# Spreading the reciprocal row sums of an attention kernel: from transposes on TensorE to a 32x32 turn on VectorE and a trip through DRAM

## The chip, the cores and the metric

One Trainium2 chip, one core. The metric is device time of the whole kernel in microseconds (us), one launch. The engines are named as in the profile: PE is TensorE (matmul), PEld its weight loads, DVE is VectorE, ACT is ScalarE, POOL is GpSimd, SP is the engine that issues nearly all DMAs. A "q" behind a name (SPq) means the engine's own queue, in which it issues and waits.

## What is computed

Cross attention with grouped heads, followed by an output projection, a residual and a layer norm. There are 8 batches of 512 query rows and 512 context rows, model width 1024, 32 query heads of 32 columns in 8 groups (one key and value head per group of 4 query heads).

```python
q = hidden_state @ Wq + bq            # 8 x 512 x 1024
k = encoder_hidden_state @ Wk + bk    # 8 x 512 x 256
v = encoder_hidden_state @ Wv + bv
scores = jnp.einsum('bkgld,bksd->bkgls', q, k) * scale + mask
attn = jax.nn.softmax(scores, axis=-1)
out = jnp.einsum('bkgls,bksd->bkgld', attn, v)
x = out.reshape(b, l, H) @ Wo + bo + hidden_state
return (x - mu) * jax.lax.rsqrt(var + EPS) * gamma + beta
```

All of it is float32. The division by the softmax sum is done last, on the output of a group: `o_sb = O_ps * (1 / sum)`. The change is about how the 1 / sum of each query row gets to the places where it is multiplied.

## The kernel before

**Work and order.** The program runs over 8 batches (t = 0 to 7) and in each over 8 groups (g), 64 groups in all, each some 25 us long. Every engine has one fixed list of steps. The lists come from a table of places (`PLACES`, one part each for the first batch, the second, the middle ones and the last): each step has a place in time, all steps are sorted by it, and each engine takes its own steps from the sorted list in that order. Places only set the order. On the chip an engine starts a step when the steps ahead of it on that engine are done and the semaphores that it waits for have been raised; SP, too, is such an engine, so a DMA that waits holds all DMAs behind it in the list.

**One group.** PE makes 16 scores (4 query blocks of 128 rows, st, by 4 heads, h; line 1942) into four banks of PSUM. DVE takes row minimum of the negated score (line 1768, called max here), ACT the exponential with its row sum (line 1666), which lands in one column of `sums` (128 partitions by 16 columns). DVE turns the 32x32 blocks of the probabilities (line 1784), and PE multiplies them with the values (line 1962, "pv") into banks 4 to 7. ACT copies these out (line 1679), and PE adds up the parts (line 1977, "sel") into bank 7, `O_ps`: 128 partitions (4 heads of 32 columns) by 512 query rows. DVE multiplies by the reciprocal sums into `o_sb` (line 1798, "norm"). In batches 0 to 6 SP stores `o_sb` to DRAM (line 1501) and loads it again one batch later for the output projection; in the last batch it is used at once. The pv of the next group waits for norm.

**The reciprocals before.** `sums` has the query rows on partitions, `O_ps` has them along its free axis. So DVE takes the reciprocal (line 1792, "recip"), POOL copies each of the 16 values of a partition 32 times into `o_sb` (line 1576, "spread"), PE turns the four 128x128 blocks of it into bank 6 (line 1990, "rbc"), and ACT copies the bank back into `o_sb` (line 1683, "rbc_out"), where norm reads it. `spread` waits until the store of the group before has left `o_sb`.

**Between the groups' steps** lie the projections: PE's matmuls of line 1881, in float32 split into a high and a low part (`w_hi` on ACT, line 1623; `w_lo` on POOL, line 1551). Their weights come through four slots, loaded by SP (lines 1421, 1428, 1433) as PE frees them. In batch 0 (and for part of batch 1) a weight half is four DMAs from the weight inputs; SP also copies the weights once, in 12 steps of four DMAs ("relay", line 1406), into a DRAM tensor from which later batches load a half with one DMA. Inputs are loaded with four DMAs a piece (`x_load`, line 1379), and the queries and keys of a group with six (`load_stack`, lines 1463 and 1464).

## Time and profile before

| | us |
|---|---|
| time of three runs | 1672.08, 1675.57, 1681.28 |
| median | 1675.57 |
| profiled execution: span from the first to the last instruction | 1673.9 |

The profiled execution's own time beside its span isn't given; the median of the runs lies 1.7 us over the span, and that is taken for what lies around the span. Busy time in the profile counts work of an engine, not its waiting or issuing; a PE matmul's end is modelled. A row of a group of instructions gives line, engine, operation, out<-in, shape, count, then busy us, mean ns of one, and the idle time of the engine just ahead of them with what ended it. A row of the time line gives start and duration in us, engine, line, operation, names, count (neighbours of one kind are merged), and in brackets the idle time before it.

### The profile page before, as it was taken

The page shows a single profiled execution, that of the slowest core. Times are in us where ns is not written, and L with a number is a line of the kernel's source. Part 1 is how long each engine was busy: PE and PEld are TensorE (multiplying, and loading weights), DVE is VectorE, ACT ScalarE, POOL GpSimd, SP SyncE. Part 2 cuts the span into 40 slices and gives each one's busy share as a digit, 9 for nine tenths or more (in the row PEclk, how much of TensorE's full clock was granted, in tenths as well). Part 3 has the DMA queues.
Part 4 walks back from the last instruction along what each step waited for, and adds up shares of the span by engine and source line. Part 5 has one row for each costly group of instructions (what it writes and reads, how often), then busy time and mean ns, then how long its engine had stood idle before and what let it go on. Part 6 is the DMA issues. An engine that isn't in the chain of part 4 may idle for free. (4 is left out here: it accounts for less than half of the span.)

```text
span 1673.9 us, 38272 instructions
## 1 busy us (share of the span) xinstructions
PE 1588.6 (95%) x14048; PEld 1105.9 (66%) x14048; DVE 1448.8 (87%) x2773; ACT 1372.5 (82%) x3186; POOL 936.8 (56%) x731
## 2 busy tenths in 40 slices
PE   4799889999999999999999999999999999999996
PEld 3565556676667766676677676677666777667664
DVE  4599889789888997899978899889998899887986
ACT  4588878769988798878988789887997879896794
POOL 6325524437745477534865359553694547856383
PEclk9899999999999999999999999999999999999998
DMA  9999885467884879748885579857788487885422
GB/s 213 224 240 220 210 223 179 110 175 181 249 245 129 186 190 271 225 117 186 228 266 174 153 177 239 268 165 162 188 253 258 131 186 193 263 263 141 106 89 101
DMA packets 357434, 325.52 MB, mean 194 GB/s; under 512 B 145792, under 2 KB 248192, under 8 KB 357248
## 3 DMA queue, kind: packets, MB, share of 16 engines
q1 hardware_dynamic: 353472, 322.55, 72.6%
q8 instruction: 111, 1.82, 0.5%
q10 hardware_dynamic: 3776, 0.54, 0.3%
q14 instruction: 75, 0.61, 0.1%
HBM read 245.38 MB, written 83.89 MB: 197 GB/s over the span
## 5 line engine op out<-in xcount | busy, mean ns | idle before, releaser
L1881 PE MATMUL bank<-ring_hi,w_sb 128*128 128x512 f32 x2368 | 787.8, 398 | 16.3 <-issue 12.1
L1666 ACT ACTIVATE probs<-probs,shift 128x512 f32<-128x512 f32 x1024 | 730.3, 719 | 44.8 <-DVE shift L1768 44.2
L1768 DVE CUSTOM_DVE_ANT_0 probs<-bank,mask_l 128x512 f32<-128x512 f32 x1024 | 654.6, 678 | 96.5 <-PE bank L1942 81.2
L1551 POOL TENSOR_TENSOR w_sb<-w_raw,w_sb 128x512 fp32r<-128x512 f32 x320 | 413.5, 1299 | 447.2 <-ACT w_sb L1623 446.9
L1784 DVE STREAM_TRANSPOSE turned_p<-probs 128x2048 f32<-128x2048 f32 x256 | 588.3, 2302 | 60.8 <-ACT probs L1666 44.2
L1881 PEld LDWEIGHTS bank<-ring_hi,w_sb 128*128 128x128 f32 x2368 | 444.0, 189 | 138.9 <-issue 38.3
L1881 PE MATMUL bank<-ring_lo,w_sb 128*128 128x512 f32 x1184 | 467.9, 395 | 0.0
L1942 PE MATMUL bank<-k_stack,q_stack 96*128 96x512 f32 x1024 | 354.7, 416 | 18.2 <-DMA q_stack<-q_hi_d 7.1
L1962 PE MATMUL bank<-turned_p,v_all 32*32 32x512 f32 x8192 | 292.7, 604 | 13.0 <-issue 7.0
L1942 PEld LDWEIGHTS bank<-k_stack,q_stack 96*128 96x128 f32 x1024 | 189.6, 191 | 141.4 <-issue 61.3
L1881 PEld LDWEIGHTS bank<-ring_lo,w_sb 128*128 128x128 f32 x1184 | 224.3, 189 | 50.6 <-issue 5.9
L1566 POOL TENSOR_TENSOR ring_lo<-ring_raw,ring_hi 128x512 fp32r<-128x512 f32 x168 | 216.0, 1296 | 71.4 <-ACT ring_hi L1635 71.4
L1962 PEld LDWEIGHTS bank<-turned_p,v_all 32*32 32x32 f32 x8192 | 140.8, 103 | 131.8 <-issue 88.0
L1623 ACT ACTIVATE w_sb<-w_raw 128x512 fp32r<-128x512 f32 x320 | 197.9, 626 | 33.3 <-DMA w_raw<-in_L_xattn_Wq_dram 11.5
L1666 ACT ACTIVATION_READ_ACCUMULATOR probs<-probs,shift 128x1 f32 x1024 | 200.3, 196 | 0.0
L1679 ACT ACTIVATE pv_sb<-bank 128x512 f32<-128x512 f32 x254 | 140.1, 592 | 39.7 <-PE bank L1962 39.6
L1557 POOL TENSOR_TENSOR part<-part,part_hi 128x512 f32<-128x512 f32 x80 | 104.3, 1304 | 106.8 <-ACT part_hi L1660 106.4
L1635 ACT ACTIVATE ring_hi<-ring_raw 128x512 fp32r<-128x512 f32 x176 | 108.6, 627 | 4.6 <-DVE ring_raw L1731 3.2
L1656 ACT ACTIVATE yT_sb<-bank,bo_c 128x512 f32<-128x512 f32 x56 | 38.4, 686 | 64.8 <-PE bank L1881 64.5
L1768 DVE DVE_READ_ACCUMULATOR2_ANT shift<- 128x1 f32 x1024 | 85.3, 83 | 0.0
L1731 DVE STREAM_TRANSPOSE ring_raw<-x_raw 128x512 f32<-128x512 f32 x116 | 79.8, 699 | 3.1 <-PE bank L1881 1.8
L1576 POOL COPY o_sb<-r_sums 128x512 f32<-128x512 f32 x64 | 39.2, 613 | 75.4 <-DMA o_d<-o_sb 42.2
(75 smaller groups left out, 967.2 us busy)
## 6 DMA issues: line engine op xcount, KB each, us to landing
w_raw<-w_d SPq DMA_DIRECT2D x144, 256.0 KB, 3.9
q_stack<-q_hi_d SPq DMA_DIRECT2D x128, 256.0 KB, 4.3
w_raw<-in_L_xattn_Wo_dram SPq DMA_DIRECT2D x128, 256.0 KB, 3.3
q_hi_d<-part_hi SPq DMA_DIRECT2D x64, 256.0 KB, 3.5
q_lo_d<-part SPq DMA_DIRECT2D x64, 256.0 KB, 3.8
q_stack<-q_lo_d SPq DMA_DIRECT2D x64, 256.0 KB, 4.2
v_all<-v_d SPq DMA_DIRECT2D x256, 64.0 KB, 2.8
out_dram<-y_sb SPq DMA_DIRECT2D x32, 512.0 KB, 4.7
```

The costliest lines, as they stand in the source:

```text
L1551: nc.gpsimd.tensor_tensor(w_sb[:, n % NW, 1, :, :], w_raw[:, n % NW, 1, :, :], w_sb[:, n % NW, 0, :, :].bitcast(F32), ALU.subtract).then_i ...
L1557: nc.gpsimd.tensor_tensor(part[:, c, :], part[:, c, :], part_hi[:, c, :].bitcast(F32), ALU.subtract)\
L1566: nc.gpsimd.tensor_tensor(lo, o_sb[:, :] if e[1] == "E" else raw_at(*x), hi.bitcast(F32), ALU.subtract).then_inc(lo_done, 1)
L1623: nc.scalar.activation(w_sb[:, n % NW, 0, :, :], w_raw[:, n % NW, 1, :, :], ACT.Copy)\
L1635: nc.scalar.activation(chunk_at(*x)[0], o_sb[:, :] if what == "E" else raw_at(*x), ACT.Copy).then_inc(hi_done, 1)
L1666: nc.scalar.activation(probs[:, st % 2, h, :], probs[:, st % 2, h, :], ACT.Exp, scale=-1.0, bias=shift[:, g % 2, i:i + 1], accum_out=sums[ ...
L1679: nc.scalar.activation(pv_sb[:, r, :], PV_ps[r][:, :], ACT.Copy).then_inc(pv_out, 1)
L1768: nc.vector.tensor_tensor_reduce(out=probs[:, st % 2, h, :], in0=S_ps[h][:, :], in1=mask_l[:, lb, :], scale=-1.0, scalar=HIGHEST, op0=ALU. ...
L1784: nc.vector.transpose(turned_p[:, :, block_of(g, st) + g % 2, :, :].rearrange("p j h c -> p h j c"), probs[:, st % 2, :, :].rearrange("p h ...
L1881: mm = nc.tensor.matmul(C[c][:, :], w_sb[:, n_w, (1, 0, 0)[third], d % 4, :], (hi, lo, hi)[third], start=(n == 0), stop=(n == 23))
L1942: nc.tensor.matmul(S_ps[h][:, :], q_stack[b][:, h, lb * P:(lb + 1) * P], k_stack[b][:, :], start=True, stop=True).then_inc(score_done, 1)
L1962: mm = nc.tensor.matmul(PV_ps[r][32 * c:32 * (c + 1), :], v_all[32 * r:32 * (r + 1), g % 2, HD * j:HD * (j + 1)], turned_p[32 * r:32 * (r ...
```

## The change

The steps `spread`, `rbc` and `rbc_out` go, and with them POOL's copy, PE's four transposes and ACT's copy of each group. `r_sums` gets 32 columns (the upper 16 zeroed once by POOL). The sums' columns are reordered, so that one head's four blocks are neighbours. After the reciprocal, which stays at its place in DVE's order, DVE turns the 32x32 blocks of `r_sums` into `sums_t` ("sums_turn"). SP stores them to a DRAM row per group with four DMAs of 16 partitions by 32 values (`sums_store`), waits for them at a later place of its list, and loads each head's 512 values into the head's 32 partitions of `o_sb` with one DMA per head, four in all (`sums_load`). `sums_load` waits as `spread` did for the store of the group before. The norm then works in place on `o_sb` and waits for the four loads. The places of all other steps stay as they are.

```diff
@@ -129,12 +129,11 @@
         ),
         "stack": (52.701, 77.364, 82.777, 111.918, 118.414, 153.577, 168.308, 197.908),
         "recip": (86.598, 105.703, 129.112, 161.423, 171.071, 205.345, 215.721, 243.462),
-        "spread": (82.601, 115.511, 130.837, 160.246, 188.712, 222.964, 233.336, 240.415),
+        "sums_store": (80.5220, 102.3625, 127.6700, 158.1970, 172.2245, 201.1715, 210.8595, 240.6580),
+        "sums_load": (82.7880, 105.3675, 134.3865, 161.7075, 191.6730, 210.0090, 224.3275, 241.3495),
         "v_load": (77.927, 82.788, 99.049, 124.782, 134.392, 160.941, 198.988, 210.865),
         "pv": (84.915, 104.601, 128.361, 152.454, 175.118, 206.271, 223.447, 242.512),
         "sel": (98.413, 118.866, 138.384, 164.408, 188.823, 215.945, 232.746, 255.261),
-        "rbc": (99.124, 120.761, 139.392, 164.962, 193.665, 216.040, 234.422, 256.753),
-        "rbc_out": (99.440, 122.636, 142.552, 165.433, 194.136, 217.463, 237.582, 258.233),
         "norm": (101.914, 120.115, 142.741, 168.028, 199.002, 218.942, 239.203, 258.449),
         "o_store": (102.368, 127.704, 153.588, 176.935, 200.131, 219.621, 240.071, 256.394),
         "mask": (24.296, 24.711, 21.366, 23.287),
@@ -303,12 +302,11 @@
         ),
         "stack": (-7.624, -1.643, 26.536, 48.796, 68.761, 99.923, 131.304, 151.496),
...
@@ -534,12 +532,11 @@
         ),
         "stack": (-8.336, 12.458, 29.717, 48.201, 71.870, 99.130, 113.984, 165.901),
         "recip": (32.055, 55.672, 87.023, 107.441, 131.672, 167.705, 188.555, 220.575),
-        "spread": (35.468, 52.659, 88.011, 106.475, 136.216, 171.661, 189.595, 226.047),
+        "sums_store": (33.2765, 53.4840, 74.2945, 103.4770, 134.4500, 166.0150, 190.6885, 213.5835),
+        "sums_load": (35.7480, 55.2240, 78.7870, 112.6475, 142.1980, 175.1490, 194.1835, 214.9420),
         "v_load": (-11.038, 30.571, 56.573, 87.481, 97.941, 145.501, 150.413, 179.039),
         "pv": (31.314, 51.805, 83.449, 109.798, 131.278, 159.868, 184.703, 217.027),
         "sel": (40.991, 61.440, 91.326, 117.961, 142.787, 175.534, 202.280, 226.585),
-        "rbc": (43.624, 67.796, 92.030, 119.288, 143.770, 177.140, 204.390, 226.926),
-        "rbc_out": (46.362, 66.648, 87.932, 123.289, 148.244, 179.029, 207.058, 225.742),
         "norm": (47.406, 77.169, 95.169, 124.487, 158.996, 178.245, 209.242, 229.576),
...
@@ -995,7 +991,9 @@
                 for n in range(PV_PARTS - 1):
                     put(at["pvp"][g][n], "pv", g, n)
                 put(at["pv"][g], "pv", g, PV_PARTS - 1)
-                for what in ("recip", "spread", "v_load", "sel", "rbc", "rbc_out", "norm"):
+                put(at["recip"][g], "recip", g)
+                put(at["recip"][g] + 0.001, "sums_turn", g)
+                for what in ("sums_store", "sums_load", "v_load", "sel", "norm"):
                     put(at[what][g], what, g)
                 if kind != "last":
                     put(at["o_store"][g], "o_store", g)
@@ -1097,6 +1095,7 @@
 
         v_d = dram("v_d", [NB * 2, P, NJ * HD], F32)
         o_d = dram("o_d", [NB * NG, P, L], F32)
+        r_d = dram("r_d", [NB * NG, GH * L], F32)
 
         w_d = dram("w_d", [12, P, KD * P], F32)
 
@@ -1111,7 +1110,8 @@
 
         shift = sb("shift", [P, 2, 16], F32)
         sums = sb("sums", [P, 2, 16], F32)
-        r_sums = sb("r_sums", [P, 16], F32)
+        r_sums = sb("r_sums", [P, 32], F32)
+        sums_t = sb("sums_t", [P, 32], F32)
         stats = sb("stats", [P, LT, 2, 6], F32)
         mean_var = sb("mean_var", [P, LT, 2], F32)
         std = sb("std", [P, LT], F32)
...
@@ -1471,6 +1466,25 @@
                     sp.dma_start(v_all[32 * r:32 * (r + 1), g % 2, :],
                                  v_d[2 * t + g // 4][HD * (g % 4):HD * (g % 4 + 1), :]).then_inc(v_in[g % 2], 16)
 
+            def store_sums(t, g):
+                G = group(t, g)
+                sp.wait_ge(sums_turned, G + 1)
+                rows = r_d[G].rearrange("(i r c) -> r i c", r=4, c=32)
+                for r in range(4):
+                    sp.dma_start(rows[r], sums_t[32 * r:32 * r + 16, :]).then_inc(sums_stored, 16)
+
+            def load_sums(t, g):
+                G = group(t, g)
+                sp.wait_ge(sums_stored, 64 * (G + 1))
+
+                if t == NB - 1 and g > 0:
+                    sp.wait_ge(lo_done, CHUNK[t, "E", g - 1])
+                else:
+                    wait(sp, out_stored, 16 * G)
+                for h in range(GH):
+                    row = r_d[G, L * h:L * (h + 1)].rearrange("(a l) -> a l", a=1)
+                    sp.dma_start(o_sb[HD * h:HD * (h + 1), :], row.broadcast_to([HD, L])).then_inc(sums_in, 16)
+
             for t, *e in STEPS:
                 kind = e[0]
                 if kind == "relay" and e[1] == 0:
@@ -1495,6 +1509,10 @@
                     load_stack(t, e[1])
                 elif kind == "v_load":
                     load_v(t, e[1])
+                elif kind == "sums_store":
+                    store_sums(t, e[1])
+                elif kind == "sums_load":
+                    load_sums(t, e[1])
                 elif kind == "o_store":
                     G = group(t, e[1])
                     sp.wait_ge(normed, G + 1)
...
@@ -1565,17 +1584,6 @@
                     pool.wait_ge(hi_done, CHUNK[x])
                     nc.gpsimd.tensor_tensor(lo, o_sb[:, :] if e[1] == "E" else raw_at(*x), hi.bitcast(F32),
                                             ALU.subtract).then_inc(lo_done, 1)
-                elif kind == "spread":
-                    G = group(t, e[1])
-                    pool.wait_ge(recip_done, G + 1)
-
-                    if t == NB - 1 and e[1] > 0:
-                        pool.wait_ge(lo_done, CHUNK[t, "E", e[1] - 1])
-                    else:
-                        wait(pool, out_stored, 16 * G)
-                    nc.gpsimd.tensor_copy(o_sb[:, :].rearrange("p (o d) -> p o d", d=HD),
-                                          r_sums[:, :].rearrange("p (a o) -> p a o", o=1).broadcast_to([P, 16, HD]))\
-                      .then_inc(spread_done, 1)
                 elif kind == "row_bias":
                     pool.wait_ge(row_res, 64)
                     pool.wait_ge(bo_in, 16)
...
@@ -1677,10 +1685,6 @@
                         else:
                             act.wait_ge(x_turned, 12)
                     nc.scalar.activation(pv_sb[:, r, :], PV_ps[r][:, :], ACT.Copy).then_inc(pv_out, 1)
-                elif kind == "rbc_out":
-                    G = group(t, e[1])
-                    act.wait_ge(rbc_done, G + 1)
-                    nc.scalar.activation(r_all[:, :], sums_bank(t, e[1])[:, :], ACT.Copy).then_inc(rbc_out, 1)
                 elif kind == "root":
                     act.wait_ge(y_mv, LT * (row_batch(t, e[1]) + 1))
                     nc.scalar.activation(std[:, :], mean_var[:, :, 1], ACT.Sqrt, bias=eps_c[:, :]).then_inc(y_std, 1)
...
@@ -1788,14 +1792,22 @@
                     g = e[1]
                     G = group(t, g)
                     dve.wait_ge(exp_done, 16 * (G + 1))
-                    wait(dve, spread_done, G)
-                    nc.vector.reciprocal(r_sums[:, :], sums[:, g % 2, :]).then_inc(recip_done, 1)
+                    if G:
+                        dve.wait_ge(sums_turned, G)
+                    else:
+                        dve.wait_ge(consts_ready, 9)
+                    nc.vector.reciprocal(r_sums[:, 0:16], sums[:, g % 2, :]).then_inc(recip_done, 1)
+                elif kind == "sums_turn":
+                    G = group(t, e[1])
+                    dve.wait_ge(recip_done, G + 1)
+                    wait(dve, sums_stored, 64 * G)
+                    nc.vector.transpose(sums_t[:, :], r_sums[:, :]).then_inc(sums_turned, 1)
                 elif kind == "norm":
                     g = e[1]
                     G = group(t, g)
                     dve.wait_ge(sel_done, G + 1)
-                    dve.wait_ge(rbc_out, G + 1)
-                    nc.vector.tensor_tensor(o_sb[:, :], O_ps[:, :], r_all[:, :], ALU.mult).then_inc(normed, 1)
+                    dve.wait_ge(sums_in, 64 * (G + 1))
+                    nc.vector.tensor_tensor(o_sb[:, :], O_ps[:, :], o_sb[:, :], ALU.mult).then_inc(normed, 1)
                 elif kind == "row_add" and e[1] == "e":
                     what, m = e[1:]
                     lt, c = m % 4, m // 4
@@ -1890,10 +1902,8 @@
                 if d == steps_[0]:
                     if what == "e":
 
-                        if m < 3:
+                        if m < 4:
                             pe.wait_ge(max_done, number(t, NG - 1, 3, m) + 1)
-                        elif m == 3:
-                            pe.wait_ge(rbc_out, NG * NB)
                         elif m < 6:
                             pe.wait_ge(pv_out, 4 * (NG * NB - 1) + m - 3)
                         elif m == 6:
@@ -1979,23 +1989,12 @@
                                               pv_sb[:, :, :].rearrange("p r (a h c) -> p r a h c", a=LT, h=GH)[:, :, :, h, :],
                                               start=True, stop=True)
                     mm.then_inc(sel_done, 1)
-                elif kind == "rbc":
-                    G = group(t, e[1])
-                    pe.wait_ge(spread_done, G + 1)
-                    to = sums_bank(t, e[1])
-                    if to is not R_ps:
-
-                        pe.wait_ge(max_done, 16 * NG * NB)
-                    for a in range(LT):
-                        mm = nc.tensor.transpose(to[:, a * P:(a + 1) * P],
-                                                 r_wide[:, a, :, :].rearrange("p h d -> p (h d)"), ident[:, :])
-                    mm.then_inc(rbc_done, 1)
                 elif kind == "y_turn":
                     what, m = e[1:]
                     n = KD * row_batch(t, what) + m
                     pe.wait_ge(c_free[m % 2], TILE[t, what, m])
 
-                    pe.wait_ge(rbc_out, group(t, Y_TURN[m]))
+                    pe.wait_ge(pv_out, 4 * (group(t, Y_TURN[m]) - 1) + 3)
                     if m > 0:
                         pe.wait_ge(y_added, n)
                     for a in range(LT):
```

## Rows read from the trace of the kernel before

**Rows 1.** The page, part 1: busy us (share of the span) and instructions of each engine.

```profile
PE 1588.6 (95%) x14048; PEld 1105.9 (66%) x14048; DVE 1448.8 (87%) x2773; ACT 1372.5 (82%) x3186; POOL 936.8 (56%) x731
```

**Rows 2.** Windows, the first batch and a middle one: stretch, length, busy by engine, clock, DMA share.

```profile
0.00:240.00 240.00, 196.61 (x1556) 132.66 (x1557) 181.31 (x338) 171.13 (x394) 109.86 (x100) 0.94 0.94 221
...
840.00:1043.00 203.00, 200.75 (x1778) 140.82 (x1777) 181.98 (x349) 173.87 (x406) 121.06 (x94) 1.00 0.74 201
```

**Rows 3.** Windows inside a middle batch: PE, PEld, DVE, ACT, POOL busy.

```profile
960.00:1000.00 40.00, 39.84 (x297) 28.86 (x297) 39.86 (x76) 35.22 (x84) 20.48 (x18) 1.00 0.84 186
1000.00:1030.00 30.00, 28.46 (x304) 18.99 (x317) 29.16 (x63) 29.55 (x64) 25.22 (x19) 1.00 0.78 206
```

**Rows 4.** Groups by line: the transposes that go, the reciprocal, and DVE's turn of 512 columns.

```profile
L1990 PE MATMUL bank<-ident,o_sb 128*128 128x128 f32 x256 | 39.3, 276 | 1.1 <-POOL o_sb L1576 1.1
...
L1792 DVE RECIPROCAL r_sums<-sums 128x16 f32<-128x16 f32 x64 | 15.5, 243 | 0.0
...
L1731 DVE STREAM_TRANSPOSE ring_raw<-x_raw 128x512 f32<-128x512 f32 x116 | 79.8, 699 | 3.1 <-PE bank L1881 1.8 <-DMA x_raw<-in_x_dram 1.1
```

**Rows 5.** Time line of PE around one group's four transposes.

```profile
870.44 0.73 PE L1881 MATMUL bank<-ring_hi,w_sb 128*128 128x512 f32 x2
871.00 0.60 PE L1990 MATMUL bank<-ident,o_sb 128*128 128x128 f32 x4
871.36 0.48 PE L1881 MATMUL bank<-ring_lo,w_sb 128*128 128x512 f32 x1
871.67 0.62 PE L1881 MATMUL bank<-ring_hi,w_sb 128*128 128x512 f32 x2
872.13 0.40 PE L1881 MATMUL bank<-ring_lo,w_sb 128*128 128x512 f32 x1
```

**Rows 6.** All waits of SP's queue from 84 to 243 us: us in total, times, longest.

```profile
SPq L1457 <- DMA q_lo_d<-part: 1.2, 1, 1.2
SPq L1390 <- DMA o_d<-o_sb: 0.4, 1, 0.4
SPq L1463 <- PE bank L1942: 0.3, 1, 0.3
```

**Rows 7.** The largest wait of SP's queue from 460 to 1460 us.

```profile
SPq L1421 <- PE bank L1881: 196.5, 50, 7.2
```

**Rows 8.** Time line of SP's queue late in the first batch.

```profile
222.66 1.94 SPq L1471 DMA_DIRECT2D v_all<-v_d  x4
224.65 2.51 SPq L1406 DMA_DIRECT2D w_d<-in_L_xattn_Wq_dram  x4
227.20 2.02 SPq L1428 DMA_DIRECT2D w_raw<-in_L_xattn_Wq_dram  x4
...
238.19 0.43 SPq L1463 DMA_DIRECT2D k_stack<-k_lo_d  x1
238.66 0.42 SPq L1464 DMA_DIRECT2D q_stack<-q_hi_d  x1
```

**Rows 9.** Time line of ACT in the first batch: weights that it waited for.

```profile
172.11 0.63 ACT L1623 ACTIVATE w_sb<-w_raw 128x512 fp32r<-128x512 f32 x1 [2.11 <-DMA w_raw<-in_L_xattn_Wv_dram]
...
231.18 0.63 ACT L1623 ACTIVATE w_sb<-w_raw 128x512 fp32r<-128x512 f32 x1 [3.08 <-DMA w_raw<-in_L_xattn_Wq_dram]
```

**Rows 10.** Time line of PE at the end of the first batch.

```profile
236.91 0.56 PE L1881 MATMUL bank<-ring_hi,w_sb 128*128 128x512 f32 x1 [3.49 <-issue]
...
243.45 0.47 PE L1942 MATMUL bank<-k_stack,q_stack 96*128 96x512 f32 x1
```

**Rows 11.** Line 1464 from 236 to 239 us: its DMAs from issue to landing.

```profile
DMA to landing us min/median/max: 3.7/4.2/4.7
```

**Rows 12.** DMA view from 84 to 243 us: all packets, and the loads of 64 KB of values.

```profile
DMA packets 53184, 35.24 MB, mean 222 GB/s; under 512 B 20853, under 2 KB 44405, under 8 KB 53166
...
v_all<-v_d SPq DMA_DIRECT2D x32, 64.0 KB, 3.8
```

**Rows 13.** Line 1471 over the whole run: the loads of 64 KB, issue to landing.

```profile
DMA to landing us min/median/max: 1.7/2.8/6.3
```

**Rows 14.** Time line of DVE, group 2 of a middle batch: the reciprocal, the norm, the next pause.

```profile
934.63 0.25 DVE L1792 RECIPROCAL r_sums<-sums 128x16 f32<-128x16 f32 x1
934.79 0.63 DVE L1768 CUSTOM_DVE_ANT_0 probs<-bank,mask_l 128x512 f32<-128x512 f32 x1
...
942.17 0.68 DVE L1798 TENSOR_TENSOR o_sb<-bank,o_sb 128x512 f32<-128x512 f32 x1
943.71 0.69 DVE L1768 CUSTOM_DVE_ANT_0 probs<-bank,mask_l 128x512 f32<-128x512 f32 x1 [0.85 <-PE bank L1942]
```

**Rows 15.** Time line of DVE near the end of batch 5: group 6's reciprocal.

```profile
1232.41 0.25 DVE L1792 RECIPROCAL r_sums<-sums 128x16 f32<-128x16 f32 x1
```

**Rows 16.** Time line of SP's queue there.

```profile
1230.09 0.75 SPq L1447 DMA_DIRECT2D v_d<-part_hi  x1
1230.94 2.66 SPq L1471 DMA_DIRECT2D v_all<-v_d  x4
```

More of the change, by code:

```diff
@@ L1167, in attention_kernel @@
         C = bank[4:6]
-        R_ps, Y_ps, O_ps = bank[6], bank[6], bank[7]
+        Y_ps, O_ps = bank[6], bank[7]
         consts_ready = sem("consts_ready")
@@ L1544, in _ @@
                   .then_inc(consts_ready, 1)
+            nc.gpsimd.memset(r_sums[:, :], 0.0).then_inc(consts_ready, 1)
             for t, *e in STEPS:
@@ L1756, in _ @@
                     lb = block_of(g, st)
-                    i = 4 * lb + h
+                    i = 4 * h + lb
                     if g == 0 and h == 0:
```

19 lines of the change are left out of this document (7 added, 12 removed).

## Prediction

> **What bounds the kernel now.** I read the page's busy times first, then windows by batch, then windows inside a batch, then the waits of SP's queue, and last the time lines where these pointed. The page puts PE at 95% and DVE at 87% [rows 1], but that is an average over two regimes. In a middle batch PE is busy 200.75 of 203 us and DVE 181.98, so PE sets the pace; in the first 240 us PE is busy only 196.61 [rows 2]. Inside a middle batch there is a stretch where DVE is as full as PE: 39.86 of 40 us against 39.84, and then 29.16 of 30 while PE falls to 28.46 [rows 3]. In these 70 us, nearly three of the batch's eight groups, work taken from PE alone returns nothing.
>
> What makes the first batch slow is SP. Between 84 and 243 us its queue waits for 1.9 us in all [rows 6]: for some 157 of 159 us it does nothing but issue, one DMA after the other. From 460 to 1460 us it waits for PE to free weight slots for 196.5 us in one row alone [rows 7]: there it has time left. In the first batch engines wait for what SP brings late: ACT sits 2.11 and 3.08 us until weights land [rows 9], and PE pauses 3.49 us at 236.91, 5.7 us after the second of these weights was taken up [rows 10]. The first score of batch 1 starts on PE at 243.45; the last DMA of its operands was issued at 238.66 and such DMAs land in 3.7 to 4.7 us, so it starts when they have just arrived [rows 8, 10, 11].
>
> **The change part by part.**
>
> *PE, the transposes that go.* Matmuls start 0.23 us apart at full pace (a pair from 871.67 to 872.13). From 870.44 two matmuls and then two more would have put the start of the fifth instruction at 871.13; it starts at 871.67. So one group's four transposes cost 0.54 us [rows 5]. The group row says 39.3 us for 64 groups, 0.61 each, ends modelled [rows 4]. I take 0.54. The gain counts where PE sets the pace: five groups of eight in each of the seven later batches, 35 x 0.54 = 19 us. Bounds: 0, if PE's busy time hides slack, and 64 x 0.54 = 35. POOL's and ACT's copies go too, but neither engine is full (56% and 82%), so I count nothing for them; if they held something up, that would be a gain on top.
>
> *DVE, the turn that is added.* No row shows a turn of 32 columns. The reciprocal of 16 columns takes 0.24 us and the turn of 512 takes 0.70 [rows 4]; the reciprocal itself holds up the next instruction by only 0.16 us [rows 14]. The turn waits for the reciprocal's own result, so it can't overlap it. I take 0.25 us, near the small end. On the path it lies only where DVE is full, three groups in seven batches: 21 x 0.25 = +5 us (bounds 2 and 15). Elsewhere DVE's pauses cover it.
>
> *SP, eight more DMAs per group.* Four loads of 64 KB, each of the new loads' size, take SP 1.99 us from first issue to the next instruction, and single issues follow each other by 0.47 us [rows 8]. Eight make 3.8 us per group. By the places in the diff, seven stores and seven loads of the first batch come ahead of batch 1's first `load_stack`: 56 x 0.47 = 26 us. SP has no pause to take them [rows 6], and PE starts on that stack when it lands [rows 8, 10, 11]. What lies behind on the queue are the weights that ACT is already waiting for and the input pieces for DVE. So the delay reaches PE. The upper bound is 26 us. The lower one: if SP's issuing is slowed by busy DMA engines, then only the added bytes count, 7 x 0.27 MB at 222 GB/s [rows 12], 8.5 us. Issues at the 0.47 us pace are by far the most, also in this stretch, so I stay near the upper end: +22 us.
>
> [...]
>
> *SP at the later batches' ends.* SP has pauses there in general, but not at the end of a batch, where masks, stacks and outputs come together. Near the end of batch 5 the store's slot lies between 1230.84 and 1230.94 on SP [rows 16], while group 6's reciprocal ends at 1232.66 [rows 15]. SP would stand 2 us and then issue for 1.9 us, 4 us late for the stack of the next batch. Where the reciprocal ends ahead of the slot it is 1.9 us. Six such ends: between 0 (all absorbed) and 24; I take +7, about 1 us each, because the stacks have been issued some us ahead elsewhere.
>
> *The norm waits for two trips through DRAM.* From the reciprocal's end to the norm there are 7.3 us in group 2 of a middle batch [rows 14]. The new chain: turn 0.25, four issues of which the last starts 1.4 us after the first, landing 2.8 [rows 13], again 1.4 and 2.8: 8.7 us, and whatever stands between on SP. So DVE stands at this norm some 1.4 us or more. What is queued behind it are the next score's max and, through it, the exponentials; PE's next pv waits for norm as well. DVE has a pause of 0.85 us right behind [rows 14] and runs behind PE's scores there, so most is absorbed. In the full stretch of DVE a late norm costs all of it. Between 0 and 4 us a batch; I take +3 over the run.
>
> *The sum*: -19 + 5 + 22 + 7 + 3 = +18 us on the span of 1673.9, and 1.7 around it: 1693.6, say 1694. For the later batches alone it is -4: nearly nothing. The first batch makes the difference.
>
> **The rivals.**
>
> R1, the first batch hides the issues (faster). The place is SP's queue from 84 to 243 us: if DMAs are issued there so long because the DMA engines are full (share 0.94 [rows 2]), more issuing replaces waiting. With nothing reaching PE in the first batch and nothing at the batches' ends, -19 + 5 = -14: 1662. It decides from the point where less than 6 us reaches PE in the first batch. Against it speak the rows in which engines wait for just these DMAs [rows 9, 10].
>
> R2, PE's gain is whole. If DVE's full stretch is only full because PE's transposes delay its scores, all 56 later groups gain 0.54: -30 + 5 + 22 + 7 = +4: 1680, no difference. Against it: in 40 us DVE had 0.14 us to spare [rows 3].
>
> R3, the delays repeat in every batch. With 26 in the first, 4 at each of six ends, and 3 at the norm of each of six batches, -19 + 5 + 26 + 24 + 18 = +54: 1730. For it speaks the slot that lies ahead of its reciprocal [rows 15, 16]; against it SP's pauses [rows 7].
>
> R4, PE's transposes cost nothing now. Then +5 + 22 + 7 + 3 = +37: 1713. For it speaks that PE's ends are modelled and that PEld is busy 66% only [rows 1]; against it the starts that move by 0.54 us [rows 5]. The Trainium skill's page "Perfetto Trace Analysis", section "Identifying the Most-Contended Engine", holds matmul busy time for a poor measure and weight load time for a good one. By that rule PE would have room and R4 would hold; the starts at an even 0.23 us bear it out little, since they leave no gap.
>
> **How the numbers follow.** What I forecast (first batch +13 to +26, later batches near even) gets 0.50, R1 0.15, R2 0.15, R3 0.08, R4 0.12. Half a per cent, 8.4 us, is about what a measurement of this kernel can tell from no change: 1667 to 1684. Slower by more holds nearly all of the forecast, R3 and R4: 0.70. R1 and the fast end of R2 give faster 0.14, the rest of R2 and the forecast's low end the same, 0.16. The range: down to 1664 it leaves out part of R1, up to 1718 it leaves out R3 and takes in R4. The forecast's own range is 1682 to 1704.
>
> **What would show it.** Right: no PE instruction of line 1990; SP's waits between 84 us and batch 1's first score still near nothing; that score some 20 us later than 243.45; each later batch as long as before within 3 us; DVE's turn near 0.2 us. R1 is shown if that first score comes within 6 us of its time before. R2 if the later batches each are 4 us shorter. R3 if SP's queue waits for DVE's turn, and ACT for weights, at every batch's end. R4 if windows of PE's own stretch are no shorter. The forecast fails if batch 1's stack isn't on the path of PE, or if an issue of the small stores costs SP far less than 0.47 us.

## The result and the profile after

| | before | after |
|---|---|---|
| median of the runs taken side by side, us | 1678.42 (4 runs, 1672.08 to 1682.06) | 1742.33 (4 runs, 1738.90 to 1753.57) |
| ratio | | 1.0399, 95% interval 1.0355 to 1.0443 |

The kernel became 4.0% slower, some 64 us; 1694 was forecast, and 1742 lies above the range. The execution profiled is the longest of the four (1753.57), so sums from its trace run about 10 us high.

The page of the kernel after, span and busy times, which answer to [rows 1]:

```profile
span 1751.8 us, 38272 instructions
PE 1596.9 (91%) x13792; PEld 1093.0 (62%) x13792; DVE 1460.4 (83%) x2837; ACT 1347.4 (77%) x3122; POOL 900.3 (51%) x668
```

Windows of the kernel after (columns as in [rows 2]):

```profile
0.00:240.00 240.00, 190.61 (x1392) 125.93 (x1392) 171.74 (x323) 155.83 (x358) 100.16 (x90) 0.92 0.85 211
840.00:1043.00 203.00, 191.38 (x1704) 131.74 (x1673) 174.12 (x332) 161.28 (x381) 107.70 (x79) 0.97 0.74 204
```

In a middle batch PE falls from 200.75 to 191.38 of 203 us, DVE from 181.98 to 174.12 [rows 2]. No engine of the list is full any more, so they wait for something that isn't in it. PE's granted clock (the first column behind the busy times) falls too, from 1.00 to 0.97.

Waits over the whole run, of PE's weight loads, PE and ACT for what SP brings (us in total, times, longest): first the kernel before,

```profile
ACT w_sb L1623 <- DMA w_raw<-in_L_xattn_Wq_dram: 11.5, 9, 3.1
PEld bank L1942 <- DMA q_stack<-q_hi_d: 9.8, 6, 6.0
ACT w_sb L1623 <- DMA w_raw<-w_d: 7.7, 6, 2.8
PE bank L1942 <- DMA q_stack<-q_hi_d: 7.1, 4, 5.5
```

then the kernel after:

```profile
PEld bank L1952 <- DMA q_stack<-q_hi_d: 36.4, 14, 5.2
ACT w_sb L1631 <- DMA w_raw<-w_d: 34.9, 19, 5.4
ACT w_sb L1631 <- DMA w_raw<-in_L_xattn_Wq_dram: 31.3, 14, 8.4
PE bank L1952 <- DMA q_stack<-q_hi_d: 28.4, 11, 4.7
DVE o_sb L1810 <- DMA o_sb<-r_d: 21.8, 7, 5.5
```

Stacks and weights now come late: 2.7 to 4.5 times the waiting. The loads of the reciprocals themselves keep DVE only seven times.

**The first batch.** SP's waits from 84 to 243 us, the answer to [rows 6] (before: 1.9 us):

```profile
SPq L1458 <- PE bank L1952: 0.7, 2, 0.4
```

and PE's time line where batch 1's first score starts, the answer to [rows 10]:

```profile
264.88 0.39 PE L1893 MATMUL bank<-ring_hi,w_sb 128*128 128x512 f32 x1
266.47 0.50 PE L1952 MATMUL bank<-k_stack,q_stack 96*128 96x512 f32 x1 [1.20 <-DMA q_stack<-q_hi_d]
```

SP issues without a pause as before, and the score comes at 266.47 instead of 243.45, 23.0 us later.

**The later batches.** The first scores of batches 2 to 7 come 21.1, 30.0, 39.8, 49.2, 57.0 and 68.3 us later than before, the end 77.9. So from batch 2 on each batch loses about 9 more. SP's waits from 460 to 1460 us, the answer to [rows 7]:

```profile
SPq L1416 <- PE bank L1893: 102.2, 38, 7.2
SPq L1428 <- PE bank L1893: 50.3, 32, 5.5
SPq L1474 <- DVE sums_t L1804: 48.3, 22, 5.1
...
SPq L1486 <- DMA r_d<-sums_t: 21.4, 16, 3.6
```

The waits for weight slots have shrunk from 196.5 to 102.2 us (L1416, L1421 before) and from 125.7 to 50.3 (L1428, L1433 before), and two new ones stand there: for the turn (L1474) and for the store's landing (L1486). How they reach PE shows in batch 5, on SP's time line,

```profile
1104.85 0.32 SPq L1428 DMA_DIRECT2D w_raw<-w_d  x1
1108.98 1.72 SPq L1474 DMA_DIRECT2D r_d<-sums_t  x4
1110.74 0.42 SPq L1428 DMA_DIRECT2D w_raw<-w_d  x1
1111.20 0.43 SPq L1437 DMA_DIRECT2D q_hi_d<-part_hi  x1
1111.68 0.43 SPq L1438 DMA_DIRECT2D q_lo_d<-part  x1
1112.21 2.03 SPq L1486 DMA_DIRECT2D o_sb<-r_d  x4
1114.35 0.36 SPq L1458 DMA_DIRECT2D k_stack<-k_hi_d  x1
...
1116.62 0.43 SPq L1459 DMA_DIRECT2D q_stack<-q_hi_d  x1
```

and on PE's:

```profile
1118.12 0.40 PE L1893 MATMUL bank<-ring_lo,w_sb 128*128 128x512 f32 x1
1122.14 1.04 PE L1952 MATMUL bank<-k_stack,q_stack 96*128 96x512 f32 x2 [3.62 <-DMA q_stack<-q_hi_d]
```

SP stands 3.8 us for the turn of batch 4's last group until 1108.98; the eight issues take 3.75 more; behind them lies the stack of batch 5's group 1. PE stands 3.62 us until that lands, and this group's first score comes 53.6 us later than before where group 0's came 49.2 later. By these numbers, an estimate, the stack would have been about in time without the wait, or without the issues.

**The clock behind a wait.** What follows that wait costs PE something more:

```profile
1122.98 1.05 PE L1893 MATMUL bank<-ring_hi,w_sb 128*128 128x512 f32 x2
1123.83 0.63 PE L1893 MATMUL bank<-ring_lo,w_sb 128*128 128x512 f32 x1
...
1127.04 0.62 PE L1893 MATMUL bank<-ring_hi,w_sb 128*128 128x512 f32 x2
1127.51 0.40 PE L1893 MATMUL bank<-ring_lo,w_sb 128*128 128x512 f32 x1
```

with the windows of these stretches,

```profile
1122.50:1125.50 3.00, 3.00 (x8) 2.30 (x7) 2.71 (x6) 1.97 (x5) 0.00 (x0) 0.50 1.04 416
1126.00:1129.00 3.00, 3.00 (x15) 2.45 (x14) 0.92 (x1) 0.00 (x0) 2.20 (x2) 1.00 0.45 150
```

Behind the 3.62 us of idling the granted clock is 0.50, that is 1.2 instead of 2.4 GHz, and matmuls start 0.43 us apart instead of 0.23. Over batches 2 to 6, from the first score of batch 2 to that of batch 7, it adds up: the kernel before, the run without transfers (below), the changed kernel.

```profile
447.75:1441.25 993.50, 980.74 (x8798) 687.99 (x8796) 895.13 (x1724) 854.81 (x1993) 585.25 (x450) 1.00 0.75 201
441.40:1427.70 986.30, 964.50 (x8642) 672.94 (x8640) 900.34 (x1762) 835.90 (x1954) 562.73 (x410) 1.00 0.72 203
468.84:1509.51 1040.67, 985.82 (x8641) 683.56 (x8641) 901.50 (x1760) 840.41 (x1954) 563.00 (x410) 0.98 0.72 203
```

For the same instructions the changed kernel needs 54.4 us more than the run without transfers. PE idles 33.1 of them, and is busy 21.3 us longer with the same work. It spends 51.2 us at 1.2 GHz against 3.4; by the two paces that costs some 22 us, an estimate that fits the 21.3. So about two fifths of what these batches lose go with the lower clock behind the waits. No run varies the clock alone.

Of DVE's steps, by line in the kernel after:

```profile
L1799 DVE RECIPROCAL r_sums<-sums 128x16 f32<-128x16 f32 x64 | 15.5, 242 | 0.0
L1804 DVE STREAM_TRANSPOSE sums_t<-r_sums 128x32 f32<-128x32 f32 x64 | 13.5, 211 | 2.0
```

The turn takes 0.21 us.

### The profile page after: what moved, and what is told of

Read it like the earlier page. It is cut to its first block and busy times, and to the rows that moved or that the text cites. A ratio compares the mean times of both kernels' runs of the same rounds, so it can differ in the third digit from the quotient of the medians.

```text
span 1751.8 us, 38272 instructions
## 1 busy us (share of the span) xinstructions
PE 1596.9 (91%) x13792; PEld 1093.0 (62%) x13792; DVE 1460.4 (83%) x2837; ACT 1347.4 (77%) x3122; POOL 900.3 (51%) x668
## 3 DMA queue, kind: packets, MB, share of 16 engines
q1 hardware_dynamic: 373952, 339.88, 70.3%
## 5 line engine op out<-in xcount | busy, mean ns | idle before, releaser
L1893 PE MATMUL bank<-ring_hi,w_sb 128*128 128x512 f32 x2368 | 797.0, 403 | 32.4 <-issue 20.5
L1893 PEld LDWEIGHTS bank<-ring_hi,w_sb 128*128 128x128 f32 x2368 | 450.8, 192 | 176.3 <-issue 68.6
L1952 PE MATMUL bank<-k_stack,q_stack 96*128 96x512 f32 x1024 | 360.8, 421 | 59.9 <-DVE shift L1772 29.0
L1972 PE MATMUL bank<-turned_p,v_all 32*32 32x512 f32 x8192 | 301.1, 620 | 24.3 <-issue 17.4
L1631 ACT ACTIVATE w_sb<-w_raw 128x512 fp32r<-128x512 f32 x320 | 197.7, 625 | 86.3 <-DMA w_raw<-w_d 34.9
L1664 ACT ACTIVATE part<-bank,bq_s 128x512 f32<-128x512 f32 x64 | 43.6, 682 | 61.1 <-PE bank L1893 56.2
```

Source lines behind the costliest of these rows:

```text
L1631: nc.scalar.activation(w_sb[:, n % NW, 0, :, :], w_raw[:, n % NW, 1, :, :], ACT.Copy)\
L1893: mm = nc.tensor.matmul(C[c][:, :], w_sb[:, n_w, (1, 0, 0)[third], d % 4, :], (hi, lo, hi)[third], start=(n == 0), stop=(n == 23))
L1952: nc.tensor.matmul(S_ps[h][:, :], q_stack[b][:, h, lb * P:(lb + 1) * P], k_stack[b][:, :], start=True, stop=True).then_inc(score_done, 1)
L1972: mm = nc.tensor.matmul(PV_ps[r][32 * c:32 * (c + 1), :], v_all[32 * r:32 * (r + 1), g % 2, HD * j:HD * (j + 1)], turned_p[32 * r:32 * (r ...
```

## The experiments

Theory: what costs is SP's list, its issues and its waits in order, and not the norm's waiting for two trips through DRAM (the rival), nor bytes on the DMA engines (a second one). All ratios are to the kernel before, run on the same chip beside each kernel.

| run | median us | ratio (95% interval) |
|---|---|---|
| no transfers | 1660.27 | 0.9908 (0.9879 to 0.9938) |
| transfers, norm doesn't wait | 1747.74 | 1.0438 (1.0404 to 1.0471) |
| issues without waits | 1722.69 | 1.0295 (1.0272 to 1.0318) |
| waits with one issue | 1669.88 | 0.9965 (0.9945 to 0.9984) |
| tiny issues without waits | 1711.70 | 1.0214 (1.0182 to 1.0246) |
| issues, wait for the turn | 1735.87 | 1.0365 (1.0326 to 1.0404) |
| issues, wait for the landing | 1728.78 | 1.0324 (1.0285 to 1.0363) |
| one store, four loads | 1705.71 | 1.0186 (1.0159 to 1.0214) |
| four stores, one load | 1824.55 | 1.0899 (1.0880 to 1.0919) |
| one store, one load | 1779.85 | 1.0633 (1.0606 to 1.0661) |
| late slots | 1740.73 | 1.0383 (1.0358 to 1.0408) |
| weight copies on GpSimd | 1727.72 | 1.0330 (1.0294 to 1.0366) |
| the same, kernel before | 1673.99 | 0.9996 (0.9976 to 1.0016) |
| one store, weight copies on GpSimd | 1703.18 | 1.0164 (1.0140 to 1.0188) |
| all eight on GpSimd | 1887.18 | 1.1250 (1.1217 to 1.1284) |
| loads on ScalarE | 1707.86 | 1.0199 (1.0168 to 1.0231) |
| groups 1 to 4 only | 1662.86 | 0.9935 (0.9912 to 0.9958) |
| groups 0 to 6 only | 1677.42 | 1.0029 (1.0014 to 1.0044) |

**No transfers.**

```diff
-                elif kind == "sums_store": store_sums(t, e[1])
-                elif kind == "sums_load": load_sums(t, e[1])
-   nc.vector.tensor_tensor(o_sb[:, :], O_ps[:, :], o_sb[:, :], ALU.mult)
+   nc.vector.tensor_tensor(o_sb[:, :], O_ps[:, :], beta_b[:, 0:L], ALU.mult)
```

> The stores and loads of the reciprocals are left out: the normalization multiplies with a row block that is in SBUF anyway, so the output is not the reference's; everything else of the change stays (no PE transposes, no spread on GpSimd, no copy on ScalarE, the 32x32 turn on VectorE). Theory A (SyncE's queue: the eight issues and two in-order waits per group hold the next batch's stack and weight loads back at every batch boundary): all of the loss goes and the gain of the middle groups stays, 1655 to 1672 us. Rival B (the norm on VectorE is late because of two trips through DRAM): the same here, 1655 to 1672. Rival C (the removed PE transposes were not on the path, or their removal costs TensorE something): 1675 to 1700.

1660: the rest of the change is a gain of 15 us, and the transfers cost 82. Rival C falls. In this run the norm waits for no reciprocals at all, so the gain is that of the transposes, the two copies and this wait together, less the turn.

**Transfers, but the norm doesn't wait.**

```diff
-   sp.dma_start(o_sb[HD * h:HD * (h + 1), :], row.broadcast_to([HD, L]))
+   sp.dma_start(r_spare[G, HD * h:HD * (h + 1), :], row.broadcast_to([HD, L]))
```

> All eight transfers per group and SyncE's waits for the turn and for the stores stay where they are, but the loads go to a spare DRAM tensor and the normalization multiplies with a row block that is in SBUF anyway (output not the reference's), so nothing but SyncE waits for the transfers. A (SyncE's queue): nearly as slow as the changed kernel, 1725 to 1745 us. B (late norms): the loss goes, 1660 to 1690 us. Both together would stand between, and the place then is their division.

1748, no faster than the changed kernel and a little above what A expected; rival B falls. SP also lacks the loads' wait for the store of the group before, here and in the runs below without loads into `o_sb`; in the changed kernel that wait is never the last to end (all 24 waits of L1486 end with the landing of the reciprocals). But the substitute isn't quite even: an issue of a load to DRAM takes SP 0.59 us (median) where one to SBUF takes 0.42. That is 0.68 us more per group, and if it costs in proportion to what issues cost below (62 us for some 4.05 per group), about 10 us: the norm's wait then costs some 5 us in the changed kernel, which the intervals don't tell from nothing.

**Issues or waits.** Issues without waits:

```diff
-   sp.wait_ge(sums_turned, G + 1)
-   sp.dma_start(rows[r], sums_t[32 * r:32 * r + 16, :])
+   sp.dma_start(rows[r], beta_b[32 * r:32 * r + 16, 0:32])
-   sp.wait_ge(sums_stored, 64 * (G + 1))
+   row = beta[0:L].rearrange("(a l) -> a l", a=1)
-   sp.dma_start(o_sb[HD * h:HD * (h + 1), :], row.broadcast_to([HD, L]))
+   sp.dma_start(r_spare[G, HD * h:HD * (h + 1), :], row.broadcast_to([HD, L]))
```

> The eight transfers per group stay at their places on SyncE, with their sizes, but nothing orders them: the stores send a constant block, the loads read an input and go to a spare DRAM tensor, the normalization multiplies with a row block (output not the reference's). SyncE waits for neither the turn nor the store. Theory A1 (issue slots: eight issues of about 0.45 us per group on a queue that is full at the batch boundaries): 1725 to 1750 us. Theory A2 (the in-order waits for the turn and for the store's landing, 73 and 39 us of SyncE in the trace of the changed kernel): 1660 to 1680 us. Half and half: 1695 to 1715.

Waits with one issue:

```diff
-   for r in range(4):
-       sp.dma_start(rows[r], sums_t[32 * r:32 * r + 16, :])
+   sp.dma_start(r_d[G, 0:512].rearrange("(i c) -> i c", c=32), sums_t[0:16, :])
-   sp.wait_ge(sums_stored, 64 * (G + 1))
+   sp.wait_ge(sums_stored, 16 * (G + 1))
-   sp.dma_start(o_sb[HD * h:HD * (h + 1), :], row.broadcast_to([HD, L]))
```

> The counterpart: SyncE waits for the turn, issues one store of a quarter of the block, waits at the load's place until it has landed, and loads nothing (normalization with a row block, output not the reference's): both waits, one issue of eight. A1 (issue slots): 1660 to 1685 us. A2 (waits): 1715 to 1745 us.

Over the 1660 without transfers the issues alone cost 62 us (some 52 at 0.42 us an issue, by the same proportion), the waits alone 10, and both 88, with the same loads as the first. The 1723 lies just under A1's range. So mostly A1, and 15 us, give or take 9 by the four intervals, are there only when waits and issues meet.

**Issue time or bytes.**

```diff
-   sp.dma_start(rows[r], beta_b[32 * r:32 * r + 16, 0:32])
+   sp.dma_start(rows[r][:, 0:2], beta_b[32 * r:32 * r + 16, 0:2])
-   sp.dma_start(r_spare[G, HD * h:HD * (h + 1), :], row.broadcast_to([HD, L]))
+   sp.dma_start(r_spare[G, 16 * h:16 * (h + 1), 0:2], row)
```

> As the run with issues alone (1722.7 us), but each of the eight transfers moves 128 bytes (output not the reference's). A1 (the time SyncE takes for an issue): 1710 to 1725 us, all or nearly all of the loss stays. Rival (the bytes and packets on the DMA engines): 1660 to 1680 us.

With next to no bytes 51 of the 62 us stay: it is the issues. SP issues as slowly: 0.59 us a load, 0.42 a store, for 128 bytes as for 64 and 2 KB.

**Which wait.** From the run with eight issues and both waits, less the landing's (its loads read `beta`):

```diff
-   sp.wait_ge(sums_stored, 64 * (G + 1))
```

> As the second run (eight issues, both waits, nobody waiting for the data: 1747.7 us), but SyncE's wait for the store's landing is gone (the loads read an input into a spare DRAM tensor; output not the reference's); the wait for VectorE's turn stays. Issues alone were 1722.7 us. If the wait for the turn is what adds to the issues: 1740 to 1750 us. If it is the wait for the landing: 1720 to 1732 us.

And less the turn's (its stores send `beta_b`):

```diff
-   sp.wait_ge(sums_turned, G + 1)
```

> The mirror: the stores send a constant block, so SyncE doesn't wait for VectorE's turn, but still waits for the landing before the four loads (output not the reference's). If the wait for the turn is what adds to the issues: 1720 to 1732 us. If it is the wait for the landing: 1740 to 1750 us. If both add: 1730 to 1740 in this run and in the one before.

1736 and 1729, where the first meets the expectation that both add and the second lies just under it. Each wait costs something: without the landing's 12 us come back from 1748, without the turn's 19, each give or take 9. Seen from the issues alone (1723), the turn's adds 13; the landing's adds 6, which the intervals don't tell from nothing. Which of the two costs more isn't told apart.

**Fewer issues.** One store (all 128 partitions, the spare rows to spare places in DRAM):

```diff
-   for r in range(4):
-       sp.dma_start(rows[r], sums_t[32 * r:32 * r + 16, :])
+   sp.dma_start(rows, sums_t[:, :])
```

> The change in full with only the stores joined: one store and four loads, five issues per group. The run with the loads joined also had five and took 1824.6 us, 82 more than the changed kernel. If issues are what costs (A1): 1700 to 1725 us here, and the joined load was slow for its shape. If any joined transfer is slow because it lands late and blocks what follows: 1760 us or more.

One load:

```diff
-   for h in range(GH): sp.dma_start(o_sb[HD * h:HD * (h + 1), :], row.broadcast_to([HD, L]))
+   rows = r_d[G].rearrange("(h a l) -> h a l", h=GH, a=1).broadcast_to([GH, HD, L])
+   sp.dma_start(o_sb[:, :], rows)
```

> The change in full with only the loads joined: five issues per group instead of eight. A1 (issue slots): about half of the way back, 1700 to 1720 us. A2 (waits): 1735 to 1750 us.

Both:

> The change in full, with one store of all 128 partitions in place of four and one load for the four heads in place of four: two issues per group instead of eight, the same waits. A1 (issue slots): 1670 to 1695 us, no slower than before. A2 (waits): 1715 to 1740 us. If one transfer for the four heads lands later than the four did (2.4 us), the norms wait longer, which the second run showed to cost little.

Three issues fewer by the stores gain 37 us, as A1 expected; three fewer by the loads lose 82. Both runs with a joined load lie far above A1 and A2. Waits of the run with four stores and one load:

```profile
PEld bank L1951 <- DMA q_stack<-q_hi_d: 60.5, 14, 8.9
DVE o_sb L1809 <- DMA o_sb<-r_d: 55.9, 23, 6.8
```

All wait longer than in the changed kernel, for this load and for others: the stacks land in 4.7 us (median) against 4.3. The Trainium skill's page "DMA: Bandwidth & Descriptors", section "Rules for kernel authors", says that an access pattern whose outermost dimension is a broadcast or other size under 16 confines a DMA to at most that many DMA engines. The joined load has the four heads outermost; the slower stacks agree with that, though no run here shows which engines carried it. But the joined store has four outermost on its DRAM side as well, and both leave the same mark in their traces: 5 updates of the semaphore per DMA, where each single one has 16. What differs is the landing, from the issue to the last of these updates (medians): 6.5 us for the joined load of 256 KB, 2.4 for each of the four; 2.4 for the joined store of 16 KB, 2.3 for each of the four. So the shape alone is not what costs; that it costs with this many bytes fits, but size and shape weren't varied apart. The same section advises to join small transfers into a large one: the joined store bears that out, the joined load does not.

**Where.** Slots of groups 6 and 7 behind the next batch's stacks:

```diff
+   if g == 6: store = max(store, shift + after["stack"][0] + 0.0005, at["w_load Q"][3][1] + 0.0005)
+   else: store = max(store, shift + after["stack"][1] + 0.0005)
+   load = max(load, store + 2.0)
```

> Only places in SyncE's order change: the stores and loads of groups 6 and 7 of the first seven batches are issued behind the next batch's first and second stack loads. A (SyncE's queue, head of line at the batch boundaries): most of the 8 to 10 us per later batch comes back and the first batch's 23 us does so in part: 1690 to 1712 us. B (late norms): the norms of these groups come later still, so 1742 to 1765 us.

1741, the same as the changed kernel: A's forecast missed, and B's lower end is nearly met. The waits of this run show an exchange:

```profile
DVE o_sb L1821 <- DMA o_sb<-r_d: 32.2, 13, 6.0
PEld bank L1963 <- DMA q_stack<-q_hi_d: 14.6, 5, 5.7
```

PE's weight loads wait 14.6 us for stacks instead of 36.4, but DVE waits 32.2 for the reciprocals instead of 21.8, and SP stands as long as before (the turn's waits and the landing's make 110.5 us, 112.1 in the changed kernel). So another order of these two groups' slots gains nothing: the stacks come earlier, and the reciprocals later.

Batch 0's 48 weight copies on GpSimd's queue, in the changed kernel and in the kernel before:

```diff
-   sp.dma_start(to[32 * r:32 * (r + 1), :, :], rows).then_inc(relay_in, 16)
+   nc.gpsimd.dma_start(to[32 * r:32 * (r + 1), :, :], rows).then_inc(relay_in, 16)
```

> The change in full; the 48 copies of weights within DRAM that batch 0 holds are issued from GpSimd's queue instead of SyncE's (there are 56 new issues in batch 0). If SyncE's issue time bounds batch 0, its 23 us go, and the first score of batch 1 comes no later than before: 1712 to 1725 us, the loss of the later batches stays. If GpSimd's issues hold its low parts back in batch 0: 1735 to 1760 us.

> The kernel before with the same 48 copies issued from GpSimd. Its SyncE issues without a pause in batch 0 too. If that is what bounds batch 0 in it as well: 1655 to 1670 us. If batch 0 is bound by the other engines there, and SyncE only keeps up: 1670 to 1680 us.

In the first, batch 1's first score comes 9.8 us later than before instead of 23.0: relieving SP gives more than half of the first batch back, though not all, and the 1728 lies between the two expectations. The second shows that the kernel before had no such loss: there SP issued without a pause, but just kept up. With one store as well:

> The change in full with one store for four (1705.7 us alone) and batch 0's 48 weight copies on GpSimd's queue (15 us less than the changed kernel alone). If the two gains add: 1689 to 1697 us. If batch 0 has no issue time left to give back after the first: 1700 to 1708 us.

1703: the gains don't add; in the first batch one store had already given much of it back (13.5 us late; with both it is 5.7).

The change's way for groups 1 to 4 of batches 1 to 6 only, with one store and four loads, and for groups 0 to 6:

```diff
+def by_dma(t, g):
+    return 1 <= t <= 6 and g in (1, 2, 3, 4)
...
+   if by_dma(t, g):
+       put(at["recip"][g] + 0.001, "sums_turn", g)
+       put(store, "sums_store", g)
+       put(load, "sums_load", g)
+   else:
+       for what in ("spread", "rbc", "rbc_out"):
+           put(at[what][g], what, g)
```

> The way of the change only for groups 1 to 4 of batches 1 to 6, with one store and four loads; all other groups spread the reciprocals by TensorE as before. SyncE's queue has its most idle time in the groups that follow these (23 to 39 in 100 of groups 2 and 3 were issue time in the kernel before). If the loss belongs to the batch boundaries and the full queue of batch 0 alone: the gain of these 24 groups stays, about half of the 15 us that the run without transfers gained, 1664 to 1672 us. If issues cost wherever they stand: 1680 to 1692 us (24 of 64 groups at the 30 us of the run with one store, less the gain).

> The same for groups 0 to 6 of batches 1 to 6: only batch 0, batch 7 and the last group of each batch stay as before. If the loss of the later batches comes from the last group's two waits and issues, which stand ahead of the next batch's first loads: no slower than the run before it, 1660 to 1672 us. If the waits and issues of groups 0, 5 and 6 do the same to the weight and stack loads beside them: 1675 to 1695 us.

The first is the fastest version in full, 0.65% under the kernel before, with the interval below 1. Its waits for stacks are those of the kernel before:

```profile
PEld bank L2003 <- DMA q_stack<-q_hi_d: 9.6, 5, 6.4
PE bank L2003 <- DMA q_stack<-q_hi_d: 7.3, 3, 5.9
```

though SP waits for turns here too (26.3 us from 460 to 1460 us). The 1663 is a little faster than expected. With groups 0, 5 and 6 as well, the gain is gone, 14.6 us more: it is not the last group alone.

**Other queues.** All eight on GpSimd, at the places of the old spread (the diff, stores likewise), and in the second run the four loads on ScalarE (`act.dma_start`) with one store on SP:

```diff
-   sp.dma_start(o_sb[HD * h:HD * (h + 1), :], row.broadcast_to([HD, L]))
+   nc.gpsimd.dma_start(o_sb[HD * h:HD * (h + 1), :], row.broadcast_to([HD, L]))
```

> The same transfers, issued from GpSimd's queue at the places where GpSimd did the spread before; SyncE's queue is that of the kernel before. A (SyncE's queue): the boundaries are as before, and the middle groups gain: 1655 to 1685 us, unless GpSimd's own waits for the stores hold its later low-part subtractions back (then up to 1715, with TensorE waiting for weights instead of for the stack). B (late norms): as the changed kernel, 1735 to 1750 us.

> The change in full: one store on SyncE (as in the run with one issue and both waits, 1669.9 us), and the four loads on ScalarE's queue, near the place where its copy of the spread reciprocals stood. If SyncE's issues and waits are all that costs: 1665 to 1685 us. If four issues of ScalarE at the 0.46 us or so that its first ones take, 1.9 us per group, delay its exponentials by what exceeds the copy that they replace (0.6 us): 64 x 1.3 us = 83 us at the most, so up to 1750.

1887 lies far above all that was expected; 1708 between the two cases of the second. GpSimd's groups by line in the first:

```profile
L1570 POOL DMA_DIRECT2D o_sb<-r_d x256 | 128.1, 506 | 110.4 <-DMA r_d<-sums_t 96.3 <-issue 14.1
L1558 POOL DMA_DIRECT2D r_d<-sums_t x256 | 125.1, 495 | 97.7 <-DVE sums_t L1815 94.9 <-issue 2.7
```

An issue takes 0.5 us there too, 253 us in all, and the two waits another 191, all ahead of the low parts that PE needs (it waits 107 us for those of L1577 and L1592). The loads come late as well:

```profile
DVE o_sb L1821 <- DMA o_sb<-r_d: 179.4, 35, 12.3
```

So late norms, rival B, do cost something in this run; how much, beside the low parts, wasn't tried apart. ScalarE's issue takes 0.44 us. The counterpart of its run is the one with one store and four loads on SP, 1706: moving the loads gained nothing. The stacks and weights come earlier, but DVE waits 51.7 us for the loads instead of 11.7. The Trainium skill's page "DMA: Bandwidth & Descriptors", section "Issuing engines are not separate DMA queues", says that starting DMAs from several engines saves only the sequencers' time, usually small against the DMA's own. Here that time, 0.42 us of a landing of 2.4, was what counted on SP, and neither of the queues tried for the reciprocals had it to spare.

**Batch by batch.** Start of each batch's first score on PE, and the end of the span, in us later than in the kernel before:

| batch | 1 | 2 | 3 | 4 | 5 | 6 | 7 | end |
|---|---|---|---|---|---|---|---|---|
| no transfers | 2.4 | -6.4 | -4.7 | -6.8 | -9.4 | -11.4 | -13.6 | -16.6 |
| waits, one issue | 2.5 | -5.6 | -6.8 | -7.3 | -8.4 | -4.6 | -4.9 | -6.4 |
| issues, no waits | 28.0 | 27.6 | 34.0 | 35.5 | 37.2 | 40.1 | 39.7 | 38.5 |
| both, norm doesn't wait | 30.4 | 34.7 | 45.4 | 52.9 | 60.9 | 70.3 | 75.6 | 79.7 |
| tiny issues | 25.9 | 26.4 | 33.0 | 34.7 | 34.9 | 36.7 | 37.0 | 35.1 |
| groups 1 to 4 only | 2.1 | -4.4 | -6.0 | -8.0 | -10.6 | -12.4 | -13.7 | -13.2 |

The first batch is lost to issues alone. From batch 2 to batch 7 (five batches) the run without transfers gains 7.2 us. Against it the waits lose 7.9, 1.6 per batch, the issues 19.3, 3.9 per batch, and both together 48.1, 9.6 per batch. The parts make 5.5. These are single executions, the one of the issues the shortest of its four and the one of both the longest, so the 15 us of the medians are the safer measure of what the meeting costs; both point the same way.

**Group by group.** The time from a group's first score to the next group's, mean of batches 2 to 6, in us against the kernel before:

| group | 0 | 1 | 2 | 3 | 4 | 5 | 6 | 7 | batch |
|---|---|---|---|---|---|---|---|---|---|
| no transfers | -0.4 | 0.3 | -0.3 | -0.8 | 0.1 | -0.4 | 0.1 | 0.1 | -1.4 |
| changed kernel | 3.2 | 3.5 | -0.4 | -0.8 | 0.1 | -0.4 | 0.1 | 4.2 | 9.4 |
| one store, four loads | 2.4 | 1.0 | 0.4 | -0.9 | 0.1 | -0.4 | 0.0 | 2.5 | 5.0 |
| groups 0 to 6 only | 1.1 | 0.0 | -0.2 | -0.6 | 0.1 | -0.5 | 0.0 | 2.6 | 2.6 |
| groups 1 to 4 only | -0.1 | 0.0 | -0.5 | -0.8 | 0.1 | -0.5 | 0.0 | -0.1 | -1.9 |

The whole loss of a later batch lies around its end: in group 7 and in groups 0 and 1 of the batch behind it. In these five batches the last three rows differ only in the groups that go by DMA, each with one store. From 1 to 4 to all groups it is 6.9 us per batch; leaving out the last group gives 2.5 of them back, and groups 0, 5 and 6 make 4.4.

## Why the prediction was wrong

- *PE's transposes and DVE's turn*, -19 + 5 = -14: the run without transfers gained 15 (interval 10 to 20). The number was met, but it isn't shown that these parts made it: they weren't tried one by one, nor apart from the copies that ACT and POOL lost and the norm's wait that this run lacks. The place held less well: 8.8 of it fell into batch 1, and batches 2 to 6 gave 1.4 each where 2.0 were forecast: there PE is busy 16.2 us less without the transposes (980.7 to 964.5; 0.41 a group where 0.54 was taken), but 9.0 of them turn into idling. R4's sign, no shorter stretches, is absent (groups 2 and 3 are 0.3 and 0.8 us shorter), though the copies may share in that; R2 finds no support (its sum left out the norm's 3 us; with them it is 1683).
- *First batch*, +22: 23.0 in the trace (20.6 over the run without transfers), by the mechanism forecast. Tiny transfers lose as much (25.9), so the lower bound, made of bytes, was the wrong reading. R1 falls with it.
- *The norm's two trips*, +3: some 5, not to be told from nothing.
- **The step that failed: "SP at the later batches' ends", +7, bounds 0 to 24.** The trace has 10.9 us per batch over the run without transfers ((68.3 - 21.1 + 7.2) / 5); by the medians the term is some 56 us: 1742 - 1660 = 82, less 21 for the first batch (23.0 - 2.4) and 5 for the norm. The step saw the place, the batch's end, and both parts, 2 us of standing and 1.9 of issuing, and was mis-sized in three ways. It counted one slot per end, group 6's in its example; by the table of groups, groups 0, 5 and 6 together cost more than the last one. It let about 3 of each 4 us be absorbed, because the stacks were thought to have been issued some us ahead. That holds in the middle of a batch, where the transfers of groups 1 to 4 cost next to nothing; at the end PE stands for the stack, 3.62 us in batch 5. And no term of the sum had the clock that PE loses behind such a wait, some 21 of the 54 us that batches 2 to 6 lose against the run without transfers.
- R3 (delays in every batch, 1730) came nearest, with its signs: SP waits for the turn, ACT for weights. It got 0.08. Its 18 us for norms are too many, its 24 for the ends too few.

What stays open: the last group's share in the change with four stores (the 2.5 of 6.9 us are for one store, from single executions), and how much of what the meeting of waits and issues costs is the clock's.

## What to carry to other kernels

An issuing queue that executes in order is an engine like the others: count its issues and its waits together for each stretch, and spend new DMAs only where its idle time lies; a mean over the run hides the full stretches. When a change is good at one place and bad at another, make it at the first only: with one store, four groups of eight in six batches gave 10 us, and all groups in all batches lost 30 (64 with four stores). And a wait of the engine that sets the pace can cost more than its length, if its clock falls behind it: compare instructions and busy time of a stretch, beside the idle time.

## What the runs showed of the hardware

- A DMA takes its issuing engine 0.42 us on SP, 0.44 on ScalarE and 0.50 on GpSimd (medians or means of the new transfers). With 128 bytes instead of 2 or 64 KB it stayed 0.42 and 0.59; it was 0.52 for the joined store and 0.59 from DRAM to DRAM.
- One load of 256 KB for four heads instead of four of 64 KB cost 82 us and landed in 6.5 us instead of 2.4; one store of 16 KB instead of four of 2 KB, with four outermost as well, gained 37 and landed in 2.4 instead of 2.3.
- Behind a wait of 3.62 us PE's granted clock was 1.2 GHz, and matmuls started 0.43 us apart instead of 0.23.
